# Three of eight layer norm tiles moved from VectorE to GpSimd, and a block of projection weights issued later

## The edit

GpSimd normalises tiles 3, 5 and 7 instead of VectorE, and its selections are split around them; VectorE keeps tile 1. SyncE issues the 256 KB of key weights (`load_w(0)`) behind tile 3 of x, not behind tile 1. The semaphores that count normalised tiles become three, one for each engine.

```diff
--- before.py
+++ after.py
@@ -52,7 +52,8 @@
 SCALE = HD ** -0.5
 NEG = -3.0e38
 PAIR_OF_ONES = float(np.array([0x3F803F80], np.uint32).view(np.float32)[0])
-DVE_TILES = (1, 3, 5, 7)
+ACT_TILES = (0, 2, 4, 6)
+POOL_TILES = (3, 5, 7)
 EARLY = 1
 PRING = 6
 MRING = 2
@@ -86,9 +87,14 @@
     return min(P, INTER - i * P)
 
 
-def xn_count(t, by_dve):
-
-    return sum((u in DVE_TILES) == by_dve for u in range(t + 1))
+def scaled_by(t):
+
+    return 0 if t in ACT_TILES else 2 if t in POOL_TILES else 1
+
+
+def xn_count(t):
+
+    return sum(scaled_by(u) == scaled_by(t) for u in range(t + 1))
 
 
 def part2_count(r, by_dve):
@@ -253,7 +259,7 @@
         std_done = sem("std_done")
         rstd_done = sem("rstd_done")
         shift_done = sem("shift_done")
-        xn_done = [sem(f"xn_done{by_dve}") for by_dve in range(2)]
+        xn_done = [sem(f"xn_done{by}") for by in range(3)]
         x_turned = sem("x_turned")
         x_moved = sem("x_moved")
         qk_done = sem("qk_done")
@@ -324,7 +330,7 @@
         W_PIECES = [slice(0, 1), slice(1, 2), slice(2, WB)]
         W_AT = {name: b for b, name in enumerate(W_BLOCKS)}
         W_PIECE_OF = [0, 1] + [2] * (WB - 2)
-        ACT_SHIFTS = ST - len(DVE_TILES)
+        ACT_SHIFTS = len(ACT_TILES)
         OT_STEPS = ST // OT
         DOWN_AT = {NKV - 2: (0,), NKV - 1: (1, 2)}
         DOWN_UPPER = {(NKV - 2, 9): 0, (NKV - 1, 6): 1, (NKV - 1, 7): 2}
@@ -339,8 +345,7 @@
 
         def wait_xn(engine, t):
 
-            by_dve = t in DVE_TILES
-            engine.wait_ge(xn_done[by_dve], xn_count(t, by_dve))
+            engine.wait_ge(xn_done[scaled_by(t)], xn_count(t))
 
         def neg_count(n):
 
@@ -431,10 +436,9 @@
                 sp.dma_start(q_stack[s][STACK:STACKM, :].rearrange("m (g c) -> m g c", c=GCOLS), neg_max_t[:, :]
                              ).then_inc(neg_in[s], 16)
 
-            load_x(0)
-            load_x(1)
-            load_w(0)
-            for t in range(2, ST):
+            for t in range(ST):
+                if t == ST // HALVES:
+                    load_w(0)
                 load_x(t)
             load_w(1)
             sp.dma_start(cos[:, :], cos_t).then_inc(tables_in, 16)
@@ -563,19 +567,26 @@
                 pool.wait_ge(wd_hi_done, i + 1)
                 pool.tensor_tensor(wd_lo[0:r, s, :], raw, wd_hi[0:r, s, :].bitcast(F32), ALU.subtract).then_inc(wd_lo_done, 1)
 
-            def set_picks():
+            def normalise(t):
+                pool.wait_ge(rstd_done, t + 1)
+                pool.wait_ge(x_turned, t - 1)
+                pool.tensor_scalar(xn[:, t % 2, :], x_in[:, t, :], mean_var[:, t, 0:1], rstd[:, t:t + 1],
+                                   ALU.subtract, ALU.mult).then_inc(xn_done[2], 1)
+
+            def set_picks(heads):
 
                 def ones(to, base, pattern):
                     pool.affine_select(out=to, in_=to, compare_op=ALU.not_equal, fill=1.0, base=base, pattern=pattern,
                                        channel_multiplier=1).then_inc(picks_set, 1)
 
-                pool.wait_ge(picks_set, 2)
                 full = PARTS * HD
-                for r in range(PARTS):
-                    rows = pick_k[:, r, 0:2 * full].rearrange("p (m d r) -> p m d r", m=2, r=PARTS)[:, :, :, r]
-                    ones(rows, 0, [[0, 2], [-1, HD]])
-                ones(pick_k[:, 0, 2 * full:], 0, [[-1, HD]])
-                for h in range(GH):
+                if not heads:
+                    pool.wait_ge(picks_set, 2)
+                    for r in range(PARTS):
+                        rows = pick_k[:, r, 0:2 * full].rearrange("p (m d r) -> p m d r", m=2, r=PARTS)[:, :, :, r]
+                        ones(rows, 0, [[0, 2], [-1, HD]])
+                    ones(pick_k[:, 0, 2 * full:], 0, [[-1, HD]])
+                for h in heads:
                     for m in range(2):
                         rows = pick_q[:, h, m, m * full:(m + 1) * full].rearrange("p (d r) -> p d r", r=PARTS)
                         ones(rows, -h * HD, [[-1, HD], [0, PARTS]])
@@ -590,7 +601,13 @@
             pool.wait_ge(const_set, 2)
             pool.memset(mask[:, 0:SEQ - P], 0.0).then_inc(const_set, 1)
             identity(ident16, 2)
-            set_picks()
+            set_picks(())
+            normalise(3)
+            set_picks((0,))
+            normalise(5)
+            set_picks((1,))
+            normalise(7)
+            set_picks((2, 3))
             last_part(0)
             pool.wait_ge(masks_in, 32)
             pool.tensor_copy(mask[:, SEQ - P:], mask_raw[:, 0, :]).then_inc(mask_set, 1)
@@ -620,7 +637,7 @@
                 act.activation(std[:, t:t + 1], mean_var[:, t, 1:2], ACT.Sqrt, bias=eps[:, :]).then_inc(std_done, 1)
 
             def normalise(t):
-                act.wait_ge(shift_done, xn_count(t, False))
+                act.wait_ge(shift_done, xn_count(t))
                 if t >= 2:
                     act.wait_ge(x_turned, t - 1)
                 act.activation(xn[:, t % 2, :], x_in[:, t, :], ACT.Identity, bias=shift[:, t:t + 1],
@@ -733,7 +750,7 @@
             for t in range(ST + 2):
                 if t < ST:
                     std_of(t)
-                if 0 <= t - 1 < ST and t - 1 not in DVE_TILES:
+                if 0 <= t - 1 < ST and t - 1 in ACT_TILES:
                     normalise(t - 1)
                 if t >= 2:
                     move_x(t - 2)
@@ -939,12 +956,9 @@
                     normalise(EARLY)
                 key_moments(t)
                 if t >= 1 and t - 1 != EARLY:
-                    inverse(t - 1, t - 1 not in DVE_TILES)
+                    inverse(t - 1, t - 1 in ACT_TILES)
                 spread(t)
-                if t - 1 in DVE_TILES and t - 1 != EARLY:
-                    normalise(t - 1)
             inverse(ST - 1, False)
-            normalise(ST - 1)
             rotate(0)
             sin_part(0)
             add_sin(0)
```

## What the kernel has to compute

```python
x = x + attn(layernorm(x), Wq, Wk, Wv, Wo)
x = x + ffn(layernorm(x), w_gate, w_up, w_down)

# x: (2, 1024, 512) float32; 32 query heads, 8 key heads, head size 16
def _layernorm(x, axis=-1, eps=1e-05):
    m = jnp.mean(x, axis=axis, keepdims=True)
    v = jnp.var(x, axis=axis, keepdims=True)
    return (x - m) / jnp.sqrt(v + eps)
# attn: q, k, v projections, rotary embedding of q and k, causal softmax, output projection
# ffn: (silu(x @ w_gate.T) * (x @ w_up.T)) @ w_down.T, inner size 1376
```

## Where the time went without the edit

| what | value |
|---|---|
| time, median of 3 runs | 176.5 us (174.88 to 176.75) |
| profiled execution: its own time | 173.89 us |
| profiled execution: span of the slowest core | 172.1 us (8 cores: 170.6 to 172.1) |
| mean granted TensorE clock, by core | 0.997 to 1.000 |
| busy: TensorE, VectorE, ScalarE, GpSimd | 93%, 67%, 54%, 36% of the span |
| chain that ended last: TensorE | 78% of the span |
| chain that ended last: loads of x | 4% of the span |

### Its profile

One profiled execution on the slowest core, in us unless ns is written; L12 is line 12 of the kernel. 1 busy time (PEld: TensorE's weight loads), 2 busy tenths in 40 slices (PEclk: granted clock), 3 DMA queues, 4 the chain that ended last, 5 costly groups with the idle time before them and its releaser, 6 DMA issues.

```text
span 172.1 us, 3939 instructions; the slowest of 8 cores (170.6 to 172.1 us)
## 1 busy us (share of the span) xinstructions
PE 159.4 (93%) x1451; PEld 117.2 (68%) x1451; DVE 115.2 (67%) x273; ACT 93.7 (54%) x203; POOL 61.7 (36%) x109
## 2 busy tenths in 40 slices
PE   6969999979779999999999998998999999999992
PEld 6958999658336454545454534546899999999991
DVE  5587688495895969987997489287355555564111
ACT  3368625533576958678785939753664444431111
POOL 8990040035760205120531355410006666665400
PEclk9999999999999999999999999999999999999999
DMA  5999402475937341564577307671013510000003
GB/s 144 218 292 342 135 0 93 137 173 148 182 77 209 94 140 52 171 202 110 201 215 232 110 26 220 171 210 53 0 18 109 160 37 0 4 0 0 0 0 122
DMA packets 11684, 20.69 MB, mean 120 GB/s; under 512 B 2530, under 2 KB 5090, under 8 KB 11538
## 3 DMA queue, kind: packets, MB, share of 16 engines
q1 hardware_dynamic: 11666, 20.46, 41.9%
HBM read 18.32 MB, written 2.10 MB: 119 GB/s over the span
## 4 chain that ended last, share of the span: by engine, by line
PE 78%; issue 7%; DVE 6%; DMA 4%; ACT 3%; SPq 1%; DVEq 0%; ACTq 0%
PE banks L1347 18%; PE banks L1238 10%; PE banks L1359 9%; PE banks L1215 8%; PE banks L1173 7%; PE banks L1255 4%; PE banks L1130 4%; PE banks L1086 4%; DMA x_in<-in_x_keys 4%; PE banks L1098 3%; DVE masked L908 2%; PE banks L1218 2%; PE banks L1078 2%; PE banks L1244 1%; DVE stats L817 1%
## 5 line engine op out<-in xcount | busy, mean ns | idle before, releaser
L908 DVE CUSTOM_DVE_ANT_0 masked<-banks,mask 128x1024 bf16<-128x1024 f32 (+3 forms) x64 | 45.8, 752 | 12.4 <-PE banks L1173 12.0
L684 ACT ACTIVATE probs<-banks 128x512 f32<-128x512 f32 (+3 forms) x88 | 40.4, 527 | 16.9 <-PE banks L1218 15.1
L1215 PE MATMUL banks<-q_stack,k_stack 115*128 115x512 bf16 (+1 forms) x96 | 28.6, 330 | 0.9 <-ACT probs L684 0.8
L1173 PE MATMUL banks<-k_stack,q_stack 112*128 112x512 bf16 (+1 forms) x96 | 24.7, 326 | 4.3 <-DVE maxima L908 4.0
L1347 PE MATMUL banks<-xn_hi,up_hi 128*128 128x256 f32 (+1 forms) x88 | 24.9, 283 | 0.4 <-DVE xn_lo L1044 0.4
L1347 PE MATMUL banks<-xn_hi,up_lo 128*128 128x256 f32 (+1 forms) x88 | 24.9, 283 | 0.0
L1347 PE MATMUL banks<-xn_lo,up_hi 128*128 128x256 f32 (+1 forms) x88 | 24.9, 282 | 0.0
L562 POOL CAST wd_hi<-wd_raw 128x512 fp32r<-128x512 f32 (+1 forms) x8 | 9.7, 1209 | 27.5 <-PE banks L1359 27.5
L1238 PE MATMUL banks<-probs,v_all 128*32 128x256 f32 (+7 forms) x448 | 18.1, 291 | 0.0
L1215 PEld LDWEIGHTS banks<-q_stack,k_stack 115*128 115x128 bf16 x96 | 9.2, 97 | 12.3 <-ACT probs L684 5.9
L564 POOL TENSOR_TENSOR wd_lo<-wd_raw,wd_hi 128x512 fp32r<-128x512 f32 (+1 forms) x11 | 15.6, 1420 | 5.6 <-ACT wd_hi L729 4.9
(11 more groups left out here) (134 smaller groups left out, 296.3 us busy)
## 6 DMA issues: line engine op xcount, KB each, us to landing
up_raw<-in_wgu_t SPq DMA_DIRECT2D x10, 512.0 KB, 6.2
wd_raw<-in_wd_t SPq DMA_DIRECT2D x10, 256.0 KB, 3.7
x_in<-in_x_keys SPq DMA_DIRECT2D x8, 256.0 KB, 7.3
q_rows<-q_rows_dram SPq DMA_DIRECT2D x8, 192.0 KB, 3.9
k_stack<-k_rows_dram SPq DMA_DIRECT2D x6, 192.0 KB, 4.1
w_in<-in_wqkv_t SPq DMA_DIRECT2D x1, 1024.0 KB, 13.8
wo_in<-in_wo_t SPq DMA_DIRECT2D x4, 256.0 KB, 3.2
k_rows_dram<-k_parts SPq DMA_DIRECT2D x2, 384.0 KB, 3.4
```

The source lines that it names most:

```text
L684: act.activation(probs[:, (NS * n + j) % PRING, at:at + cols], ring_ps[i % ERING][:, 0:cols], ACT.Exp, scale=SCALE).then_inc(ring_read, 1)
L908: dve.tensor_tensor_reduce(masked[:, i % MRING, 0:w], max_ps[:, b0:b0 + w], mask[:, SEQ - w:], 1.0, NEG, ALU.add, ALU.max, maxima[:, n % 2 ...
L1173: mm = pe.matmul(max_ps[:, b0 + k0:b0 + k1], q_stack[s][0:STACK, g * GCOLS:(g + 1) * GCOLS], k_stack[0:STACK, n, k0:k1], start=True, stop= ...
L1215: mm = pe.matmul(ring_ps[i % ERING][:, at:at + cols], k_stack[0:STACKM, n, t * P:(t + 1) * P], q_stack[s][0:STACKM, q0:q0 + cols], start=T ...
```

## Timing with the edit

Run time went up by 0.73%.

The changed kernel takes 177.01 us (median of 21 runs, 175.43 to 179.55). The kernel before, run beside it as often, takes 175.6 us (174.2 to 178.54). The ratio is 1.0073, with a 95% interval of 1.0047 to 1.0100: about 1.3 us slower, where 0.9 us faster was forecast. Medians are over all executions, while ratios and intervals go by the undisturbed ones alone (no die at a lower clock than the other, and none far above the fastest), so a ratio is not the quotient of the two medians.

A forecast was written before the change was run, and what follows sets the result against it. The prediction took data, then TensorE without a gap, to bound the path: 1.0 us of transfer less about 0.1 gave 0.9 us off, 176.5 - 0.9 = 175.6 us, 80% range 173.9 to 177.1.

The forecast's parts named there:

- TensorE bounds the stage from the turn of tile 2 on: Layer norm to first maxima: waits nearly all TensorE from 12.02 us, so starting it earlier counts in full.
- GpSimd needs about 1.16 us for a tile: Normalising tiles 3, 5, 7: GpSimd's 128x512 subtraction took 1.16 us, about twice VectorE's time; extra 0.6 us each.
- the extra time fits in the 1.1 to 1.4 us: Tiles 3 and 7: VectorE had them ready 1.1 to 1.4 us before their turn; GpSimd's extra 0.6 us fits.
- taking 256 KB from ahead of tile 2 is worth 0.9 us: Loads of x: about 1.0 us less transfer ahead of tile 2, less about 0.1 for the rest of the stage.
- The strongest way to the other side: GpSimd over 2 us per tile from shared operands, TensorE waits 0.8 us at three tiles: 177.9 us; over 1% slower 0.08.
- a sign of it: VectorE's first normalisation took 1.31 us beside a GpSimd fill, cited for shared operands slowing both engines.

## Looking back

### Why the prediction was wrong

The forecast was 175.6 us, 0.9 us faster than before; the time is 177.01 us, 1.3 us slower, which is on the other side of no change. That it lies in the range given (173.9 to 177.1 us) is luck: the range stood around 176.5 us for the kernel before, which took 175.6 us when run beside the changed one. The main cause of the measured outcome is GpSimd's time for a tile: 2.08 us, where VectorE took 0.55 to 0.60. With the engine move alone and the loads as before the kernel took 176.56 us against 174.98 (ratio 1.0069); with half the columns left out on GpSimd, 1.23 us for an operation, it took 174.36 against 174.98 (ratio 0.9945), and the loss was gone. It shows in full because GpSimd's first tile also starts late: the reciprocal that it needs stands in VectorE's program behind the statistics of tile 4. With that reciprocal moved ahead of them the kernel took 174.86 us against 174.98 (ratio 0.9985), so both are needed for the loss; the place of the reciprocal is old, and the length is what the change brought.

- **That TensorE bounds the stage from the turn of tile 2 on, so that time won or lost there counts in full: right for what is lost, not for what is won.** The first maxima (VectorE's first instruction of the attention stage) moved back by 1.41 us and the spans of the cores at full clock grew by 1.40. But with the load order alone only 0.55 of the 1.04 us won at tile 2 reached the first maxima.
- **That GpSimd needs about 1.16 us for a tile, read from a subtraction of two tensors of the same shape: wrong, and the step that failed.** The operation with two scalars per partition took 2.07 to 2.09 us on every core. The row read had the shape, but neither the operation nor the output: it was a difference of two tensors written as bf16. The profile of the kernel before also had GpSimd differences of 128x512 with 32-bit output, at 1.43 us in the mean, and no operation of the same kind (`TENSOR_SCALAR`) wider than 8 columns, so nothing there gave 2.08 us, but the price was open upwards. With half the columns, 1.23 us and so near the 1.16 assumed, the kernel was faster than before (ratio 0.9945): this term alone turns the sign. The difference of 0.85 us between 512 and 256 columns is 3.3 ns per column. The Trainium skill, "GPSIMD Engine Reference", section "4.1 Engine selection", puts elementwise work with two inputs at about half of VectorE's speed and with one input at roughly line rate; the trace disagrees for this operation, which has one tensor input and took about 3.5 times VectorE's time (2.08 against 0.55 to 0.60 us).
- **That the extra time fits in the 1.1 to 1.4 us by which VectorE had a tile ready ahead of its turn: wrong at 2.08 us, in two ways.** With 1.23 us per operation it did fit: from the turn of tile 3 to that of tile 7 took 5.31 us, against 5.27 before. What was not looked at shows at 2.08 us. First the ring of the two `xn` buffers: tile 5 is written into the buffer of tile 3, so GpSimd's 2.08 us, TensorE's 0.66 us and the hand-overs follow each other, 2.97 us for two tiles where TensorE needs about 2.6. That is 0.67 us from tile 3 to tile 7. Then the start: behind the statistics of tile 4, GpSimd began at 11.47 us (mean of the cores) though tile 3's statistics began at 8.45. TensorE turned tile 3 at 13.62 us, 0.69 us later than before. With the reciprocal put ahead of tile 4, GpSimd began at 9.69 us.
- **That taking 256 KB from ahead of tile 2 is worth 0.9 us: right at tile 2, too large at the end.** Alone, the load order turned tile 2 1.04 us earlier and gave 174.35 us against 174.98 (ratio 0.9970, 0.9935 to 1.0005), 0.35 us in the spans. The prediction followed the transfers to tile 3, but not to tile 4. The weights now stand between them, so tile 4 has as much ahead of it as before and does not come earlier, and TensorE waits for it: 1.75 us from the turn of tile 3 to that of tile 4, not 1.31. Together with the engine move even this gain was lost: the whole change was no better than the move alone (1.0073 against 1.0069), as the earlier tile 2 only left TensorE longer in front of tile 3, whose turn hung on the statistics of tile 4.
- **The strongest way to the other side, over 2 us for a tile and a time 1.4 us above before: the duration and the size came, but not for its reason, nor in its places.** It blamed operands shared with VectorE, and put 0.8 us at each of three tiles. Measured were about 1.3 us more in front of tile 3 (2.73 us behind the turn of tile 2, not 1.45) and about 0.35 for each of tiles 5 and 7. GpSimd's operation took 2.07 to 2.09 us on all cores, whether VectorE was at work beside most of it (tile 3) or idle for the first 0.78 us of it (tile 7, 17.00 to 17.78 us on core 6), so no wait on VectorE is seen in it. The Trainium skill, "SBUF — State Buffer", section "Who interferes with whom", says that GpSimd and VectorE's two-port modes take a shared pair of ports in turns, the second waiting in full; VectorE ran statistics beside GpSimd here, and the trace shows neither of them slower. Such a wait is in the traces all the same, where the prediction had seen a sign of it: VectorE's normalisation of tile 1, at 1.31 us, waited for a GpSimd fill, in both kernels alike (the last part has the rows). It is not what the change altered.

### What to carry to other kernels

Before work moves to a slower engine, take its time from a row of the same operation, not only of the same shape: the guess of twice VectorE's time was low by almost a factor of two here. If there is no such row, let the price stay open upwards. Then walk the ring it stands in, buffer to buffer, and ask which instruction releases its start in the other engine's program order: an early input is worth nothing if the scalar that goes with it is computed behind the next tile. Moving a load back brings forward only the loads that it jumps behind: here tiles 2 and 3, and not tile 4. Work that hangs on a load further back gains nothing.

### What the runs showed of the hardware

- GpSimd's subtract-and-multiply with two float32 scalars per partition took 2.08 us for 128x512 and 1.23 us for 128x256: from these two an estimate of 3.3 ns per column and about 0.4 us fixed. Its difference of two tensors of 128x512 took 1.16 us with bf16 output, VectorE's subtract-and-multiply 0.55 to 0.60 us. That the operation with one tensor input is the slower one was not expected; why was not tried.
- In these traces VectorE's normalisation and a GpSimd fill (a write of constants) wait for each other. Core 3 of the kernel before:

```profile
3.31 3.51 POOL L589 MEMSET k_stack<- 32x4096 f32 x1
...
6.35 0.75 DVE L839 TENSOR_SCALAR xn<-x_in,mean_var,rstd 128x512 f32<-128x512 f32 x1
```

  The fill ends at 6.82 us and the normalisation at 7.10. In the six kernels, 40 of the 48 cores start this normalisation (tile 1) between 5.75 and 6.53 us, and on all 40 it ends at 7.09 to 7.11 us, whenever it started, so it took 0.57 to 1.36 us. Four that started at 6.59 to 6.65 us took 0.55 us. The other four started at 6.70 us or later, ran into the next fill, and ended at 8.00 or 8.01 us, again 0.28 us behind the end of the fill. Core 1 of the kernel before is one of them:

```profile
6.80 1.21 DVE L839 TENSOR_SCALAR xn<-x_in,mean_var,rstd 128x512 f32<-128x512 f32 x1
...
6.88 0.85 POOL L591 MEMSET mask<- 128x896 bf16 x1
```

  That next fill took 0.85 us on these four and 1.01 to 1.11 us on the others, where it was issued while VectorE was still at its normalisation. Statistics on VectorE beside GpSimd's normalisation took 0.65 to 0.70 us, as without it.
- A single core can lose some 2 us to the TensorE clock in otherwise equal executions, whatever the kernel. In the profiled execution of the changed kernel it happened to core 6, the slowest. Two adjacent stretches of that core (us: PE, PEld, DVE, ACT, POOL busy, granted clock, DMA share, GB/s):

```profile
48.00:52.00 4.00, 2.24 (x14) 1.06 (x13) 3.67 (x10) 2.52 (x7) 2.27 (x6) 1.00 0.28 74
52.00:56.00 4.00, 3.81 (x25) 1.51 (x26) 2.03 (x6) 1.20 (x4) 0.26 (x1) 0.57 0.69 181
```

  The granted clock fell to 0.57 on average, for the most part its lower level of 1.2 GHz, after TensorE had been busy 2.24 of 4 us. Core 2, busy 2.20 of the same 4 us, kept 1.00, so what decides it stays open. Cores with a mean clock under 0.993 spanned 173.44 us against 171.69 in the kernel before (in 12 of 28 executions there was one) and 175.11 against 173.09 in the changed one (11 of 17). So the 2.9 us between the slowest cores of the two profiles, where the ratio gives 1.3, are two things: the clock of core 6 (175.0 us), and the late tile 4 of core 0, which at a clock of 0.999 spanned 174.5.
